# Attention on one Trainium2 core: the maxima's high parts and the row normalisation on ScalarE, the low parts and the turn one head later

## The chip, the cores and the metric

The kernel runs as one program on one core of a Trainium2 chip. The metric is the device time of one execution in microseconds, as a median of several executions. The core has TensorE (matrix products into the banks of PSUM), VectorE and ScalarE (elementwise work and reductions), GpSimd (elementwise work here, and the issue of gathers) and SyncE, whose queue issues most DMAs.

## The reference

The input `x` is 32 sequences of 256 rows of 128 numbers. Four blocks follow each other, each on a normalised `x` and added to it: a recurrent block, a mixture of experts, an attention, and the mixture of experts again. Only the attention is touched. Cut to what matters (16 heads of 8 numbers, rank 32):

```
x = x + attn_b(layernorm(x), ...)

qkv = x @ W_qkv                                  # q, k, v of 16 heads
ql = einsum('bhtd,hdr->bhtr', q, W_q_lsr)        # 8 -> 32 numbers per head
kl = einsum('bhsd,hdr->bhsr', k, W_k_lsr)
scores = einsum('bhtr,bhsr->bhts', ql * lsr_core[None, :, None, :], kl) * scale
attn = softmax(where(causal, scores, -inf), axis=-1)
y = einsum('bhts,bhsd->bhtd', attn, v)           # then @ W_o

layernorm(x) = (x - mean(x)) / sqrt(var(x) + 1e-5)
```

## The kernel before

The program runs stage after stage: the recurrent scan, the first mixture of experts, the attention, the second mixture of experts. The attention is the function `attention`; it works through the 32 sequences one by one, each in a *step* of 16 *heads* (`step(i, p)` on every engine, the sequence is `4 * i + p`). All engines run the same steps, each with its own list of instructions in a fixed order; semaphores hold them together. A step of sequence b does several things at once:

- for sequence b, per head: the transposed scores (`st_pass`, TensorE), their exponential twice, in f32 and rounded to f16 (`exps`, ScalarE, L2031 and L2034), the difference of the two (GpSimd, L1814, `att_pl`), and four heads later the product with v (`pv`, TensorE);
- for sequence b+1, per head: the scores (`s_pass`, TensorE) and the maximum of each row over three blocks of 128 columns (`maxima`, VectorE, L2128). The rows' maxima must be known before the exponentials of the next step;
- for sequence b+2: the projections q01, q23, k01, k23 and v, each a product (TensorE), a copy to `raw` (ScalarE, L2021 and L2023) and a low part (VectorE, L2120);
- for sequence b+3: the *front*: the outputs of the experts, which gathers have fetched, are added (L2084), statistics (L2089, L2093), the reciprocal standard deviation (ScalarE, `rstd_log` and `rstd`), the normalised rows `xn` (L2096), their transpose (L1834), and its split in two f16 parts (`x_high`, `x_low`);
- for sequence b-1: the division by the row sums, the output product and the residual.

How the maxima get into the scores: the maxima of a half (8 heads) are joined (`larger`, L2137), scaled and written as an f16 high part (`high`, L2142) and an f16 low part (`low`, L2146) into `mrow`; TensorE turns them (`turn_max`, L1892), VectorE casts the result to `mst` (`rows`, L2153), and four DMAs on SyncE's queue (`place`, L1732) copy two rows each into the query tile `qz`, next to the query's own numbers. The transposed scores of a half wait for all four copies (`m_in`). The first half of sequence b+1 is done in step b, in time for head 0 of the next step; the second half in the next step, in time for its head 8. Names ending in 0 are of the first half, in 1 of the second.

The tables ahead of the function say at which head each piece stands: `MAXI_SECOND_AT` and `MAXI_FIRST_AT` for the pieces of the maxima, `TURN_SECOND_AT` and `TURN_FIRST_AT` for the turns, `FRONT_DVE_AT`, `FRONT_ACT_AT`, `FRONT_PE_AT` for the front, `PROJ_..._AT` for the projections. Within one head VectorE does: pieces of the second half, the reduction, projection, tail, pieces of the first half, front. ScalarE does: exponentials, projection, tail, front. A piece that comes to an engine early waits there, and what stands behind it waits too. SyncE's queue has in a step: the load of b+3, the residual's load, the copies of the second half, the eight copies that spread the queries, two stores, and the copies of the first half of the next sequence.

## Time and profile before

| what | value |
|---|---|
| median of 3 runs (lowest, highest) | 2425.61 us (2422.84, 2427.11) |
| the profiled execution, its span | 2426.64 us, 2424.9 us |
| busy share of the span: TensorE, VectorE, ScalarE, GpSimd | 69%, 79%, 59%, 56% |
| attention stage, first and last high part (L2142) | 1164.6 to 1821.2 us |
| of 100 us of it (1300 to 1400): TensorE, VectorE, ScalarE, GpSimd busy | 86.05, 92.72, 79.88, 87.94 us |
| the same, TensorE's granted clock | 1.00 |

Busy times are unions of an engine's own instructions; matrix products overlap, and their ends are modelled. Neighbouring instructions of VectorE and ScalarE overlap too: the next one starts before the row of the one ahead has ended, so the distance of two starts is often shorter than a row's duration. Most of the program lies outside the attention (0 to about 1100 us and from about 1846 us).

### The profile page before, as it was taken

The page shows a single profiled execution, that of the slowest core. Times are in us where ns is not written, and L with a number is a line of the kernel's source. Part 1 is how long each engine was busy: PE and PEld are TensorE (multiplying, and loading weights), DVE is VectorE, ACT ScalarE, POOL GpSimd, SP SyncE. Part 2 cuts the span into 40 slices and gives each one's busy share as a digit, 9 for nine tenths or more (in the row PEclk, how much of TensorE's full clock was granted, in tenths as well). Part 3 has the DMA queues.
Part 4 walks back from the last instruction along what each step waited for, and adds up shares of the span by engine and source line. Part 5 has one row for each costly group of instructions (what it writes and reads, how often), then busy time and mean ns, then how long its engine had stood idle before and what let it go on. Part 6 is the DMA issues. An engine that isn't in the chain of part 4 may idle for free. (4 is left out here: it accounts for less than half of the span.)

```text
span 2424.9 us, 52034 instructions
## 1 busy us (share of the span) xinstructions
PE 1681.3 (69%) x16780; PEld 1360.4 (56%) x16780; DVE 1910.0 (79%) x4976; ACT 1430.6 (59%) x3721; POOL 1348.4 (56%) x1494
## 2 busy tenths in 40 slices
PE   4575766666645589993788888888886559999000
PEld 2454444545435278882577777777775437887000
DVE  7999999999978867773899999999984877777121
ACT  5676767676632357772577777777874226777000
POOL 3555555545520065543588888888872025553774
PEclk8777787878765589996899999999996559999555
DMA  1001000000231023341111112221213102333222
GB/s 28 14 14 27 14 27 14 27 14 26 83 103 56 2 69 81 82 76 48 34 52 51 53 52 55 54 55 50 55 30 114 35 14 75 80 82 72 73 79 57
DMA packets 188965, 122.58 MB, mean 51 GB/s; under 512 B 24320, under 2 KB 177824, under 8 KB 188704
## 3 DMA queue, kind: packets, MB, share of 16 engines
q1 hardware_dynamic: 154016, 75.18, 11.2%
q0 software_dynamic: 17408, 35.69, 6.5%
q10 hardware_dynamic: 17280, 8.40, 1.2%
q8 instruction: 144, 2.36, 0.4%
q14 instruction: 117, 0.96, 0.1%
HBM read 66.22 MB, written 44.04 MB: 45 GB/s over the span
## 5 line engine op out<-in xcount | busy, mean ns | idle before, releaser
L1039 POOL DMA_INDIRECT ffn_xs<-normed,ffn_tokeni x288 | 273.7, 950 | 481.8 <-DVE posi L1390 282.5
L1814 POOL TENSOR_TENSOR att_pl<-att_p,att_ph 128x384 f16<-128x384 f32 x512 | 463.1, 922 | 102.8 <-ACT att_ph L2034 93.7
L323 POOL TENSOR_TENSOR sq<-states,qS 128x256 f32<-128x256 f32 x256 | 250.6, 979 | 305.7 <-DVE states L733 303.7
L543 ACT ACTIVATE decayed<-states,alpha 128x64 f32<-128x64 f32 x1024 | 272.2, 336 | 177.5 <-DVE states L733 175.9
L2128 DVE TENSOR_REDUCE att_mx<-bank 128x3 f32<-128x384 f32 x512 | 276.2, 549 | 53.5 <-PE bank L1875 50.4
L379 PE MATMUL bank<-sq,ident 128*128 128x128 f32 x1024 | 250.2, 415 | 92.7 <-POOL sq L323 92.7
L2031 ACT ACTIVATE att_p<-bank 128x384 f32<-128x384 f32 x512 | 251.9, 492 | 101.0 <-PE bank L1908 75.8
L1224 ACT ACTIVATE ffn_h<-bank,b_cols 128x256 f32<-128x256 f32 x576 | 226.2, 474 | 130.2 <-PE bank L1134 118.6
L379 PEld LDWEIGHTS bank<-sq,ident 128*128 128x128 f32 x1024 | 221.0, 243 | 128.0 <-POOL sq L323 100.0
L2034 ACT ACTIVATE att_ph<-bank 128x384 f16<-128x384 f32 x512 | 253.0, 494 | 0.0
L1147 PE MATMUL bank<-w_h,ffn_hh 128*128 x1152 | 228.2, 224 | 16.0 <-DVE ffn_hl L1409 4.8
L1147 PE MATMUL bank<-w_h,ffn_hl 128*128 x1152 | 224.4, 220 | 2.2 <-issue 2.2
L1409 DVE TENSOR_TENSOR ffn_hl<-ffn_h,ffn_hh 128x512 f16<-128x512 f32 x288 | 205.3, 713 | 23.8 <-ACT ffn_hh L1233 5.7
L1147 PE MATMUL bank<-w_l,ffn_hh 128*128 x1152 | 221.6, 220 | 2.7 <-issue 2.6
L1874 PE MATMUL bank<-att_kp,att_qz 128*128 128x256 f16 (+1 forms) x1024 | 172.3, 251 | 17.4 <-DVE att_mx L2128 16.6
L1923 PEld LDWEIGHTS bank<-att_vx,att_ph 128*128 128x128 f16 x3072 | 178.3, 97 | 7.5 <-POOL att_pl L1814 1.5
L1923 PE MATMUL bank<-att_vx,att_ph 128*128 128x9 f16 x3072 | 177.9, 168 | 1.3 <-POOL att_pl L1814 1.3
L1923 PE MATMUL bank<-att_vx,att_pl 128*128 128x9 f16 x1536 | 162.9, 167 | 0.0
L1134 PE MATMUL bank<-ffn_xh,w_h 128*128 128x256 f16 x576 | 160.3, 278 | 0.5 <-issue 0.5
L1134 PE MATMUL bank<-ffn_xl,w_h 128*128 128x256 f16 x576 | 160.3, 278 | 0.0
L1134 PE MATMUL bank<-ffn_xh,w_l 128*128 128x256 f16 x576 | 160.2, 278 | 0.0
L1062 POOL DMA_INDIRECT ffn_yg<-slots,posi x128 | 120.9, 944 | 61.1 <-issue 61.1
(327 smaller groups left out, 5130.6 us busy)
## 6 DMA issues: line engine op xcount, KB each, us to landing
slots<-ffn_ys SPq DMA_DIRECT2D x144, 128.0 KB
ffn_x_all<-x SPq DMA_DIRECT2D x16, 512.0 KB, 4.7
normed<-ffn_xn ACTq DMA_DIRECT2D x32, 256.0 KB, 2.3
att_qz<-att_qp SPq DMA_DIRECT2D x256, 32.0 KB
ffn_xs<-normed,ffn_tokeni POOLq DMA_INDIRECT x288
xin<-in_x SPq DMA_DIRECT2D x64, 64.0 KB, 2.0
xres<-in_x SPq DMA_DIRECT2D x64, 64.0 KB, 2.0
x<-x SPq DMA_DIRECT2D x64, 64.0 KB, 1.8
```

Of the source, the lines that this page charges most:

```text
L323: nc.gpsimd.tensor_tensor(sq[:, t, :].rearrange("p (h i j) -> p h i j", h=HL, i=D), states[:, t, :].rearrange("p (h i j) -> p h i j", h=HL ...
L379: ins = nc.tensor.matmul(ps_a[:, P * n:P * n + P], ident[:, :], sv[:, :, j], start=(j == 0), stop=(j == D - 1))
L543: ins = nc.scalar.activation(decayed[:, 64 * h:64 * h + 64], states[:, (t - 1) % TC, 64 * h:64 * h + 64], ACT.Copy, scale=alpha[p][:, t, h ...
L1039: pool.indirect_dma_start(xs[j % AHEAD][:, r, :], None, A["normed"], bass.IndirectOffsetOnAxis(ap=tokeni[:, BR * j + r:BR * j + r + 1], ax ...
L1134: ins = nc.tensor.matmul(o, X.w1[w][:, bass.ds(e, 1), c, :].rearrange("p o d -> p (o d)"), x[b][:, :], start=(n == 0), stop=(n == 2))
L1147: ins = nc.tensor.matmul(ps_y[b][:, P * r:P * r + P], h[b][:, c, P * r:P * r + P], X.w2[w][:, bass.ds(e, 1), c, :].rearrange("p o d -> p ( ...
L1224: nc.scalar.activation(h32[b][:, c, :], bank[2 + 2 * b + c // 2][:, BS * (c % 2):BS * (c % 2) + BS], ACT.Relu, bias=X.b1[:, bass.ds(e, 1), c],
L1814: nc.gpsimd.tensor_tensor(pl[:, h % RP, :], p32[:, h % RP, :], ph[:, h % RP, :], ALU.subtract).then_inc(low_done, 1)
L1923: ins = mm(ps_y[p % 2][:, at_y:at_y + D + 1], pt[:, h % RP, o:o + P], vx[p][:, s, h, a, :], start=(n == 0), stop=(n == len(todo) - 1))
L2031: a(p32[:, h % RP, :], ps_st[h % 2][:, 0:SW], ACT.Exp, scale=2.0 ** (-2 * AS)).then_inc(exp_done, 1)
L2034: a(ph[:, h % RP, :], ps_st[h % 2][:, 0:SW], ACT.Exp, scale=2.0 ** (-2 * AS)).then_inc(high_done, 1)
L2128: v.tensor_reduce(mx[p % 2][:, h, :], ps_s[h % 2][:, 0:SW].rearrange("p (a n) -> p a n", n=P), AX_X, ALU.max).then_inc(max_done, 1)
```

## The change

The high parts of the maxima (`high0`, `high1`) go from VectorE to ScalarE (`maxi_high`): after the exponentials of head 9 for the first half, after those of head 0 for the second, ahead of the projection's copy of the same head. They get a semaphore of their own, `maxi_act`. The low parts stay on VectorE, one head later (head 10 instead of 9, head 1 instead of 0), the turns too (11 and 3 instead of 10 and 2), and the casts `rows` (12 and 4 instead of 11 and 3). The joins `larger` stay where they are.

The normalised rows go from VectorE to ScalarE: an `Identity` with the scale `rstd` and the bias `shift`, both one column per row, after the exponentials of head 11 instead of VectorE's head 12. VectorE makes `shift`, minus the mean times `rstd`, for both blocks in one instruction of two columns at head 11. The transposes and the load two sequences later now wait for ScalarE's semaphore.

```diff
-FRONT_DVE_AT = dict(add00=1, add01=1, add10=6, add11=6, stats0=8, stats1=8, aggr0=8, aggr1=8, xn0=12, xn1=12, x_low=15)
-FRONT_ACT_AT = dict(rstd_log=9, rstd=9, x_high=14)
+FRONT_DVE_AT = dict(add00=1, add01=1, add10=6, add11=6, stats0=8, stats1=8, aggr0=8, aggr1=8, shift=11, x_low=15)
+FRONT_ACT_AT = dict(rstd_log=9, rstd=9, xn0=11, xn1=11, x_high=14)
...
-MAXI_SECOND_AT = dict(larger1=0, high1=0, low1=0, rows1=3)
-MAXI_FIRST_AT = dict(larger0=9, high0=9, low0=9, rows0=11)
-TURN_SECOND_AT, TURN_FIRST_AT = 2, 10
+MAXI_SECOND_AT = dict(larger1=0, low1=1, rows1=4)
+MAXI_FIRST_AT = dict(larger0=9, low0=10, rows0=12)
+MAXI_ACT_AT = {0: 1, 9: 0}
+TURN_SECOND_AT, TURN_FIRST_AT = 3, 11
...
             def load(i, p):
...
-                    sp.wait_ge(front_dve, at(FRONT_DVE, b - 2, "xn1"))
+                    sp.wait_ge(front_act, at(FRONT_ACT, b - 2, "xn1"))
...
             def front(i, p):
...
-                pe.wait_ge(front_dve, at(FRONT_DVE, b, "xn1"))
+                pe.wait_ge(front_act, at(FRONT_ACT, b, "xn1"))
...
+                elif name.startswith("xn"):
+                    k = int(name[-1])
+                    act.wait_ge(front_dve, at(FRONT_DVE, b, "shift"))
+                    if not under(b, 1):
+                        act.wait_ge(front_pe, b)
+                    ins = a(xn[:, k, :], xin[p % 2][:, k, :], ACT.Identity, bias=shift[:, k:k + 1], scale=rstd[:, k:k + 1])
...
+            def maxi_high(i, p, n):
+                b = NBUF * i + p
+                act.wait_ge(maxi_dve, at(MAXI, b, f"larger{n}"))
+                if not under(b, 1):
+                    act.wait_ge(maxi_pe, 2 * b + n - 1)
+                a(mrow[n][:, :, :, 3 * D], mx[p % 2][:, HH * n:HH * n + HH, 0:3:2].rearrange("p h k -> p k h"), ACT.Copy,
+                  scale=-(2.0 ** (-2 * AS))).then_inc(maxi_act, 1)
...
                     exps(i, p, h)
+                    if MAXI_ACT_AT.get(h) == 1:
+                        maxi_high(i, p, 1)
+                    elif MAXI_ACT_AT.get(h) == 0 and later(i, p, 1):
+                        maxi_high(*later(i, p, 1), 0)
...
-                elif name.startswith("xn"):
+                elif name == "shift":
                     dve.wait_ge(front_act, at(FRONT_ACT, b, "rstd"))
-                    ins = v.tensor_scalar(xn[:, k, :], xin[p % 2][:, k, :], mv[:, k, 0:1], rstd[:, k:k + 1],
-                                          ALU.subtract, ALU.mult)
+                    ins = v.scalar_tensor_tensor(shift[:, :], mv[:, :, 0], -1.0, rstd[:, :], ALU.mult, ALU.mult)
...
-                elif name[:-1] == "high":
-                    dve.wait_ge(maxi_dve, at(MAXI, b, f"larger{n}"))
-                    if not under(b, 1):
-                        dve.wait_ge(maxi_pe, 2 * b + n - 1)
-                    ins = v.tensor_scalar(mrow[n][:, :, :, 3 * D], m[:, :, 0:3:2].rearrange("p h k -> p k h"),
-                                          -(2.0 ** (-2 * AS)), None, ALU.mult)
                 elif name[:-1] == "low":
-                    dve.wait_ge(maxi_dve, at(MAXI, b, f"high{n}"))
+                    dve.wait_ge(maxi_act, 2 * b + n + 1)
```

What the change does to the lists of instructions is shown at three places. The line numbers of the changed kernel are shifted by up to 21.

On VectorE, the start of a step: `att_mx<-att_mx` is the join larger1, `att_mrow` the high and low parts, TENSOR_REDUCE the reduction of a head, `att_xin` the adds, `att_qp` the low part of q01, `att_mst` the cast. Before:

```order
L2137 TENSOR_TENSOR att_mx<-att_mx 128x8
L2142 TENSOR_SCALAR att_mrow<-att_mx 128x16
L2146 SCALAR_TENSOR_TENSOR att_mrow<-att_mx,att_mrow 128x16
L2128 TENSOR_REDUCE att_mx<-bank 128x3 x2
L2084 SCALAR_TENSOR_TENSOR att_xin<-att_yg,gates,att_xin 128x128 x2
L2128 TENSOR_REDUCE att_mx<-bank 128x3
L2120 SCALAR_TENSOR_TENSOR att_qp<-att_raw,q_low,bank 128x512
L2153 CAST att_mst<-bank 128x512
L2128 TENSOR_REDUCE att_mx<-bank 128x3 x2
```

The changed kernel, at the same place:

```order
L2157 TENSOR_TENSOR att_mx<-att_mx 128x8
L2148 TENSOR_REDUCE att_mx<-bank 128x3
L2160 SCALAR_TENSOR_TENSOR att_mrow<-att_mx,att_mrow 128x16
L2148 TENSOR_REDUCE att_mx<-bank 128x3
L2105 SCALAR_TENSOR_TENSOR att_xin<-att_yg,gates,att_xin 128x128 x2
L2148 TENSOR_REDUCE att_mx<-bank 128x3
L2140 SCALAR_TENSOR_TENSOR att_qp<-att_raw,q_low,bank 128x512
L2148 TENSOR_REDUCE att_mx<-bank 128x3
L2167 CAST att_mst<-bank 128x512
```

The high parts are gone, the low parts stand behind the first reduction instead of ahead of it, and the cast behind the fourth reduction instead of the third.

On VectorE, heads 9 to 12 of the same step: `att_kp` is the low part of k23. Before:

```order
L2128 TENSOR_REDUCE att_mx<-bank 128x3
L2137 TENSOR_TENSOR att_mx<-att_mx 128x8
L2142 TENSOR_SCALAR att_mrow<-att_mx 128x16
L2146 SCALAR_TENSOR_TENSOR att_mrow<-att_mx,att_mrow 128x16
L2128 TENSOR_REDUCE att_mx<-bank 128x3
L2120 SCALAR_TENSOR_TENSOR att_kp<-att_raw,k_low,bank 128x512
L2128 TENSOR_REDUCE att_mx<-bank 128x3
L2153 CAST att_mst<-bank 128x512
L2128 TENSOR_REDUCE att_mx<-bank 128x3
L2096 TENSOR_SCALAR att_xn<-att_xin,att_mv,att_rstd 128x128 x2
```

The changed kernel, at the same place:

```order
L2148 TENSOR_REDUCE att_mx<-bank 128x3
L2157 TENSOR_TENSOR att_mx<-att_mx 128x8
L2148 TENSOR_REDUCE att_mx<-bank 128x3
L2140 SCALAR_TENSOR_TENSOR att_kp<-att_raw,k_low,bank 128x512
L2160 SCALAR_TENSOR_TENSOR att_mrow<-att_mx,att_mrow 128x16
L2148 TENSOR_REDUCE att_mx<-bank 128x3
L2117 SCALAR_TENSOR_TENSOR att_shift<-att_mv,att_rstd 128x2
L2148 TENSOR_REDUCE att_mx<-bank 128x3
L2167 CAST att_mst<-bank 128x512
```

The low parts have moved behind the reduction of head 10 and the low part of k23; the cast has moved behind one reduction more; the shift stands behind the reduction of head 11, and the two normalisations are gone.

On ScalarE, heads 9 and 10: `att_p` and `att_ph` are a head's exponentials, `att_raw` the copy of k23, `att_lnv` and `att_rstd` the reciprocal standard deviation. Before:

```order
L2031 ACTIVATE att_p<-bank 128x384
L2034 ACTIVATE att_ph<-bank 128x384
L2023 ACTIVATE att_raw<-bank,k_const 128x512
L1998 ACTIVATE att_lnv<-att_mv,att_eps 128x2
L2001 ACTIVATE att_rstd<-att_lnv 128x2
L2031 ACTIVATE att_p<-bank 128x384
L2034 ACTIVATE att_ph<-bank 128x384
```

The changed kernel, at the same place:

```order
L2047 ACTIVATE att_p<-bank 128x384
L2050 ACTIVATE att_ph<-bank 128x384
L2039 ACTIVATE att_mrow<-att_mx 128x16
L2031 ACTIVATE att_raw<-bank,k_const 128x512
L2000 ACTIVATE att_lnv<-att_mv,att_eps 128x2
L2003 ACTIVATE att_rstd<-att_lnv 128x2
L2047 ACTIVATE att_p<-bank 128x384
L2050 ACTIVATE att_ph<-bank 128x384
```

The high parts (`att_mrow<-att_mx`) stand between head 9's exponentials and the copy of k23.

## Rows read from the trace of the kernel before

**Rows 1.** TensorE's timeline, one step: start us, us, engine, line, operation [idle before <-releaser]

```profile
1403.60 0.28 PE L1905 MATMUL bank<-att_qz,att_kp 128*128 128x256 f16 x1 [0.17 <-issue]
...
1403.78 0.27 PE L1908 MATMUL bank<-mask_st,identb 128*128 128x256 bf16 x1
...
1404.05 0.27 PE L1875 MATMUL bank<-mask_ts,identb 128*128 128x256 bf16 x1
...
1409.81 0.28 PE L1860 MATMUL bank<-att_xh,wq_h 128*128 128x256 f16 x1 [0.37 <-DVE att_mst L2153]
...
1410.47 0.27 PE L1905 MATMUL bank<-att_qz,att_kp 128*128 128x256 f16 x1
...
1418.69 0.40 PE L1892 MATMUL bank<-ident,att_mrow 128*128 128x128 f16 x4 [1.02 <-DVE att_mrow L2146]
...
1422.52 0.44 PE L1834 MATMUL bank<-ident,att_xn 128*128 128x128 f32 x2 [0.80 <-DVE att_xn L2096]
...
1424.65 0.28 PE L1905 MATMUL bank<-att_qz,att_kp 128*128 128x256 f16 x1 [0.16 <-issue]
```

**Rows 2.** The DMA queue's timeline, same step: the copies of the turned maxima.

```profile
1420.85 2.70 SPq L1732 DMA_DIRECT2D att_qz<-att_mst  x4
```

**Rows 3.** The DMA queue's timeline, a later step: the same copies.

```profile
1505.05 3.01 SPq L1732 DMA_DIRECT2D att_qz<-att_mst  x4
```

**Rows 4.** TensorE's timeline, the start of that later step.

```profile
1509.24 0.28 PE L1905 MATMUL bank<-att_qz,att_kp 128*128 128x256 f16 x1 [0.55 <-DMA att_qz<-att_mst]
```

**Rows 5.** VectorE's timeline, the step of the first group.

```profile
1404.76 0.86 DVE L2142 TENSOR_SCALAR att_mrow<-att_mx 128x16 f16<-128x16 f32 x1
1405.66 0.86 DVE L2146 SCALAR_TENSOR_TENSOR att_mrow<-att_mx,att_mrow 128x16 f16<-128x16 f32 x1
1406.40 1.01 DVE L2128 TENSOR_REDUCE att_mx<-bank 128x3 f32<-128x384 f32 x2
1407.33 0.69 DVE L2084 SCALAR_TENSOR_TENSOR att_xin<-att_yg,gates,att_xin 128x128 f32<-128x128 f32 x2
...
1411.32 0.55 DVE L2128 TENSOR_REDUCE att_mx<-bank 128x3 f32<-128x384 f32 x1
...
1417.27 0.16 DVE L2137 TENSOR_TENSOR att_mx<-att_mx 128x8 f32<-128x8 f32 x1
1417.46 0.91 DVE L2142 TENSOR_SCALAR att_mrow<-att_mx 128x16 f16<-128x16 f32 x1
1418.40 0.23 DVE L2146 SCALAR_TENSOR_TENSOR att_mrow<-att_mx,att_mrow 128x16 f16<-128x16 f32 x1
...
1418.97 0.73 DVE L2120 SCALAR_TENSOR_TENSOR att_kp<-att_raw,k_low,bank 128x512 f16<-128x512 f16 x1
...
1420.14 0.68 DVE L2153 CAST att_mst<-bank 128x512 f16<-128x512 f32 x1
...
1421.21 1.26 DVE L2096 TENSOR_SCALAR att_xn<-att_xin,att_mv,att_rstd 128x128 f32<-128x128 f32 x2
```

**Rows 6.** ScalarE's timeline, the same step.

```profile
1404.46 0.50 ACT L2031 ACTIVATE att_p<-bank 128x384 f32<-128x384 f32 x1
1404.83 0.51 ACT L2034 ACTIVATE att_ph<-bank 128x384 f16<-128x384 f32 x1
...
1417.21 0.69 ACT L2023 ACTIVATE att_raw<-bank,k_const 128x512 f16<-128x512 f32 x1
```

**Rows 7.** ScalarE's groups by form, 1200 to 1800 us: busy, mean ns | idle before.

```profile
L2023 ACT ACTIVATE att_raw<-bank,k_const 128x512 f16<-128x512 f32 x58 | 40.0, 689 | 10.6 <-PE bank L1860 10.6
...
L2039 ACT ACTIVATE att_yT<-bank 128x256 f32<-128x256 f32 x29 | 11.1, 384 | 0.0
```

**Rows 8.** GpSimd's timeline, the same step.

```profile
1404.65 1.78 POOL L1814 TENSOR_TENSOR att_pl<-att_p,att_ph 128x384 f16<-128x384 f32 x2 [0.42 <-ACT att_ph L2034]
...
1418.46 0.97 POOL L1798 DMA_INDIRECT att_yg<-slots,att_place_of  x1
```

**Rows 9.** GpSimd's groups, 1200 to 1800 us.

```profile
L1814 POOL TENSOR_TENSOR att_pl<-att_p,att_ph 128x384 f16<-128x384 f32 x457 | 414.1, 922 | 62.7 <-ACT att_ph L2034 54.1
```

More of the change, by code:

```diff
@@ L1639, in attention @@
         xn = sb("xn", [P, TB, E])
+        shift = sb("shift", [P, TB])
         xh, xl = ([sb(f"{n}{p}", [P, T], F16) for p in range(2)] for n in ("xh", "xl"))
@@ L1662, in attention @@
         stats_seen = sem("stats_seen")
-        (ready, cleared, front_dve, front_act, front_pe, proj_pe, proj_act, proj_dve, maxi_dve, maxi_pe, tail_dve, tail_pe,
+        (ready, cleared, front_dve, front_act, front_pe, proj_pe, proj_act, proj_dve, maxi_dve, maxi_act, maxi_pe, tail_dve, tail_pe,
          tail_act, s_ps, max_done, st_ps, exp_done, high_done, low_done, pv_done) = (
             sem(n) for n in ("ready", "cleared", "front_dve", "front_act", "front_pe", "proj_pe", "proj_act", "proj_dve",
-                             "maxi_dve", "maxi_pe", "tail_dve", "tail_pe", "tail_act", "s_in_psum", "max_done",
+                             "maxi_dve", "maxi_act", "maxi_pe", "tail_dve", "tail_pe", "tail_act", "s_in_psum", "max_done",
                              "st_in_psum", "exp_done", "high_done", "low_done", "pv_done"))
@@ L2045, in _ @@
                     proj(name, 0, p)
+            act.wait_ge(ready, 2 + 2 + 2 * NBUF)
+            maxi_high(0, 0, 0)
             for name in FRONT_ACT:
                 front(name, 0, 2)
-            act.wait_ge(ready, 2 + 2 + 2 * NBUF)
             def step(i, p):
```

## The prediction

> **What bounds the kernel now.** I read the share of each engine first, then one steady step of the attention stage in the timelines of TensorE, the DMA queue, VectorE, ScalarE and GpSimd, from one start of a step to the next. VectorE is the fullest engine there (the small table), but a full engine is not yet the path, so the step is followed by its releases. Times below, where they carry a plus sign, count from the start of the step, the first score matmul of head 0, at 1403.60; the next one starts at 1424.65, so a step is 21.05 us [rows 1].
>
> What starts a step is a landing. The fourth and last copy of the row of maxima is issued by 1420.85 + 2.70 = 1423.55, and the step starts 1.10 us later [rows 1, 2]. The profile calls TensorE's last wait there "issue", but in one later step it names the wait: 0.55 us for the DMA of att_mst, with the issues over at 1505.05 + 3.01 = 1508.06 and the matmul at 1509.24, 1.18 later [rows 3, 4]. Back from there: the copies are issued as soon as the cast of the turned maxima is done (1420.14 + 0.68 = 1420.82), the cast stands behind the turn at 1418.69, and the turn waited 1.02 us for the low parts (1418.40 to 1418.63) [rows 1, 5]. So from the turn to the next step there are 5.96 us: 1.45 to the cast, 4.51 from the cast to the landing.
>
> From the start of the step to the turn VectorE is the path: larger1, high1 (1404.76) until 1405.62, low1 until 1406.52, two reductions, the two adds at 1407.33, and the cast for which TensorE's second query projection waits 0.37 us (1409.81); then the reduction of head 5 at 1411.32, and on to larger0 at 1417.27, the high parts (0.91) and the low parts (0.23) [rows 1, 5]. From head 5 to larger0 the change leaves the order as it is, so that stretch, 5.95 us, is kept.
>
> **The change part by part, in one step.** VectorE loses both normalisations (1.26 us together at 1421.21) and both high parts (0.86 and 0.91), and gains one shift of 128x2 [rows 5]: nearly 3 us less work. None of that counts unless it lies between the landing and the turn, or between the turn and the landing.
>
> Start of the step (before: head 5's reduction at +7.72). By then everything of the step before is done, as TensorE waits for the landing, so I begin at the start itself. The score signal of head 0 comes at 1403.78 + 0.27, or +0.45, the one for its maxima at 1404.05 + 0.27, +0.72 [rows 1]. The first reduction runs +0.76 to +1.23 (0.47, as the pair of 1.01 holds an overlap). ScalarE takes its two exponentials from +0.49, 0.37 apart, the second ending 0.51 later, at about +1.36 [rows 6]; the high parts follow beside its end and are ready at about +1.45. Their cost has no row of this form: 128x16 lies between nothing and the 0.384 us of a 128x256 copy [rows 7]; I take 0.2, near the fixed part. Then low1 is ready at +1.47, but GpSimd starts its subtraction of head 0 at about +1.41 (an estimate: 0.05 behind its exponential), and one takes 0.89 (two run together 1.78) [rows 8]. In the row of before low1 ran from 1405.66 to 1406.52, over exactly the second of these subtractions (until 1406.43), while the other low parts, at 1418.40, met none and took 0.23 [rows 5, 8]. So I let low1 wait until +2.3. The second reduction follows until +2.77. The adds (0.69 for two) read two SBUF tiles like low1, and GpSimd's next subtraction lasts until about +3.2; waiting for it they end at +3.7, else at +3.4. After that VectorE is the path: reduction 0.47, the first query's low part 0.65 (such a piece is 0.73 with 0.08 of overlap), reduction 0.47, cast; the turn itself is one head later but waits for nothing now. The cast ends at +5.97, the query projection starts at +6.03 (before: +6.21), and 0.66 + 0.72 us later head 5's maxima are there: +7.45, against +7.72. Gain 0.27, or 0.57 if the adds do not wait.
>
> A rule of the Trainium skill speaks against the change at this place: by SBUF — State Buffer, section "Who interferes with whom", a VectorE instruction with two SBUF inputs contends with a GpSimd instruction that reads SBUF, and the later one waits for the whole of the other. The low1 row agrees (0.86 us against 0.23). By the rule the adds wait too (gain 0.27); by the row alone only low parts do (gain 0.57).
>
> The turn of the first half (before: 1.42 us from larger0 at 1417.27 to the turn). Now ScalarE writes the high parts behind larger0 (1417.46) until about 1417.69, and only then the key projection's copy, which before began at 1417.21: 0.69 us, until 1418.38 [rows 6]. VectorE's low parts stand behind the key's low part, which waits for that copy: 1418.42, and 0.65 us later, 1419.07, the low parts; the turn is 0.29 behind their start, as now: 1419.36 instead of 1418.69. Loss 0.67. GpSimd is issuing a gather from 1418.46 to 1419.43, so no subtraction is in the way of low0 [rows 8].
>
> From the turn to the landing (before 5.96). VectorE does a reduction (until 1419.65), then the shift; GpSimd's subtraction follows the gather, from 1419.43 to about 1420.35, so the shift may wait until about 1420.45 or take 0.2. The reduction of head 12 can't start before 1419.36 + 0.23 (the turn; its 0.40 is with its tail) + 0.72 + 0.04 = 1420.35, so the shift's wait costs 0 to 0.12. Then 0.47, then the cast: 1.46 to 1.58 behind the turn, before 1.45. The queue's 2.70 and the landing's 1.10 are unchanged. Loss 0.01 to 0.13.
>
> At no cost: the normalisation on ScalarE. One 128x128 piece lies between the 0.384 of 128x256 and the 0.689 of 128x512 with a bias column; I take 0.45, twice, 0.9 us [rows 7]. From the turn (1418.69) to the transposes of the new rows (1422.52, 0.80 of it waiting) TensorE did three heads and a projection in 3.03 us; four heads take some 4.0, and 5.96 are there until the landing [rows 1]. Those 2 us hide it; without them it costs at most 0.9 a step. The loads that now wait for ScalarE's normalisation are those of two batches on, a step behind it.
>
> Sum of a step: between -0.57 + 0.67 + 0.01 = +0.11 and -0.27 + 0.67 + 0.13 = +0.53; middle 0.32. With the structure above there are 30 steps (the last two have no projection; there the low parts follow at once, perhaps 1 us back): 30 x 0.32 - 1 = +9 us. The profiled execution took 2426.64 us (span 2424.9), 1.03 above the median of the runs shown: 2425.61 + 9 = 2435 us.
>
> **The rivals.**
>
> *Ports do not meet.* Low1 and the adds find no subtraction running. Then low1 ends at +1.57, the second reduction waits for head 1's maxima (+1.50) and the chain reaches the query projection at +5.3: gain 0.91, the sum of a step -0.91 + 0.67 + 0.01 = -0.23, in all -7: 2419 us. For it: the margin by which the subtraction is first is only 0.06 us. Against it: both wait for the same exponential, and ScalarE's high parts come after it.
>
> *VectorE's relief counts in full.* If the start of a step does not hang on the landing, the next limit is GpSimd: in the 600 us of steady steps it waited 54.1 us for ScalarE [rows 9], so its own work is 91% of a step, and 1.9 us could go from each of the 28 steps with gathers: -53, 2373 us. For it: VectorE's digits on the page are nines, and every longer wait of TensorE is for VectorE. Against it: the landing at the same distance in both steps read.
>
> *The low parts of the first half meet a subtraction* (slower still). Low0 begins at 1419.07, 0.36 us ahead of the end of the gather's issue. If the copy or the key's low part is later by that much, it waits for a whole subtraction, as low1 did, some 0.8 us, the turn and all behind it with it: 0.32 + 0.8 = 1.12 a step, +33: 2459 us. It decides at a delay of 0.36 us.
>
> *The halves cancel:* gain and loss within 0.16 of each other in a step, within 5 us in all: 2426 us.
>
> **How the numbers follow.** About 0.2%, 4.9 us, is what a measurement of this kernel can tell from no change. Forecast (both ports' waits at least in part, +5 to +16 us) 0.41, cancelled 0.19, ports do not meet 0.17, relief in full 0.10, low parts meet a subtraction 0.13. Slower by over 0.2% is the forecast and the third rival, less a little that falls within it: 0.52; faster is the ports and the relief: 0.27; the same 0.21. The range leaves out the relief in full and most of the third rival's upper half: 2412 to 2456; the forecast's own is 2429 to 2442.
>
> **What would show it.** Right: the start of a step still 1.1 us behind the last copy's issue; TensorE waiting at the start of the step for 1.5 to 2 us; the turn some 1.9 us behind larger0, before 1.42; low1 at about 0.9 us; key copy at ScalarE directly behind the high parts. Wrong: GpSimd busy without a gap (relief in full), low1 at 0.2 us and the second query projection before +5.6 (ports), low0 at 0.9 us (third rival), or a step in which TensorE waits for the normalised rows for longer than now.

## The result: 2453.51 us, slower by 1.15%

The changed kernel took 2453.51 us (median of 6 runs, 2453.03 to 2454.73), the kernel before, run beside it, 2426.16 us (6 runs): a ratio of 1.0115, 95% interval 1.0102 to 1.0128. The prediction said slower, 2435 us. The direction held and the time lies in the wide range, but the loss is 27.3 us where 9 was forecast, three times as much, and above the forecast's own range (2429 to 2442). So the reasons matter more than the sign.

The profiled execution took 2453.76 us (span 2452.0). From the first start of a step to the last (31 steps) it took 674.0 us, before 649.3: 24.7 of the 27 us are in the attention's steps. An ordinary step now takes 21.59 us instead of 21.05. Here is one, first TensorE's timeline, in the columns of [rows 1], to be held against them:

```profile
1609.92 0.28 PE L1907 MATMUL bank<-att_qz,att_kp 128*128 128x256 f16 x1 [1.48 <-DMA att_qz<-att_mst]
...
1616.19 0.28 PE L1862 MATMUL bank<-att_xh,wq_h 128*128 128x256 f16 x1 [1.06 <-DVE att_mst L2167]
...
1625.53 0.40 PE L1894 MATMUL bank<-ident,att_mrow 128*128 128x128 f16 x4 [0.79 <-DVE att_mrow L2160]
...
1627.85 0.41 PE L1836 MATMUL bank<-ident,att_xn 128*128 128x128 f32 x2
...
1631.51 0.28 PE L1907 MATMUL bank<-att_qz,att_kp 128*128 128x256 f16 x1 [1.48 <-DMA att_qz<-att_mst]
```

The step runs from 1609.92 to 1631.51. TensorE waits for the landing at both ends, for 1.48 us, and the new rows are transposed (1627.85) 3.66 us ahead of the next start without any wait: the normalisation on ScalarE is hidden. The second query projection still waits for VectorE's cast, 1.06 us where it was 0.37. VectorE in the same step, answering to [rows 5]:

```profile
1608.74 0.41 DVE L2120 TENSOR_TENSOR att_xl<-bank,att_xh 128x256 f16<-128x256 f32 x1
1609.07 2.32 DVE L2157 TENSOR_TENSOR att_mx<-att_mx 128x8 f32<-128x8 f32 x1
1611.31 0.55 DVE L2148 TENSOR_REDUCE att_mx<-bank 128x3 f32<-128x384 f32 x1
1611.78 0.57 DVE L2160 SCALAR_TENSOR_TENSOR att_mrow<-att_mx,att_mrow 128x16 f16<-128x16 f32 x1
1612.23 0.55 DVE L2148 TENSOR_REDUCE att_mx<-bank 128x3 f32<-128x384 f32 x1
1612.69 1.25 DVE L2105 SCALAR_TENSOR_TENSOR att_xin<-att_yg,gates,att_xin 128x128 f32<-128x128 f32 x2
...
1617.60 0.56 DVE L2148 TENSOR_REDUCE att_mx<-bank 128x3 f32<-128x384 f32 x1 [0.29 <-PE bank L1877]
...
1623.56 0.16 DVE L2157 TENSOR_TENSOR att_mx<-att_mx 128x8 f32<-128x8 f32 x1
1623.80 0.56 DVE L2148 TENSOR_REDUCE att_mx<-bank 128x3 f32<-128x384 f32 x1
1624.59 0.75 DVE L2140 SCALAR_TENSOR_TENSOR att_kp<-att_raw,k_low,bank 128x512 f16<-128x512 f16 x1 [0.23 <-ACT att_raw L2031]
1625.25 0.22 DVE L2160 SCALAR_TENSOR_TENSOR att_mrow<-att_mx,att_mrow 128x16 f16<-128x16 f32 x1
...
1625.81 0.15 DVE L2117 SCALAR_TENSOR_TENSOR att_shift<-att_mv,att_rstd 128x2 f32<-128x2 f32 x1
1626.55 0.56 DVE L2148 TENSOR_REDUCE att_mx<-bank 128x3 f32<-128x384 f32 x1 [0.58 <-PE bank L1877]
```

The row to stop at is the second. The join of the second half's maxima (larger1), eight columns, takes 2.32 us, and 0.16 us as larger0 in the same step. The column of waits shows nothing there, since the engine counts as busy while it is held. GpSimd shows why; these are its single rows:

```profile
1608.59 0.96 POOL L1800 DMA_INDIRECT att_yg<-slots,att_place_of  x1
1609.57 0.92 POOL L1816 TENSOR_TENSOR att_pl<-att_p,att_ph 128x384 f16<-128x384 f32 x1
1610.43 0.92 POOL L1816 TENSOR_TENSOR att_pl<-att_p,att_ph 128x384 f16<-128x384 f32 x1
1611.35 0.91 POOL L1816 TENSOR_TENSOR att_pl<-att_p,att_ph 128x384 f16<-128x384 f32 x1
```

The subtractions of the heads 14, 15 and 0 follow one another, and the join ends at 1609.07 + 2.32 = 1611.39, 0.04 behind the end of the second (1610.43 + 0.92). In the kernel before the same join (the line is L2137 there) came 0.97 us behind the start of its step:

```profile
1404.57 0.16 DVE L2137 TENSOR_TENSOR att_mx<-att_mx 128x8 f32<-128x8 f32 x1
```

There GpSimd had been waiting for the exponentials of the last head of the step before (the 0.42 us of [rows 8]); the join began 0.08 us ahead of that head's subtraction, and nothing held it. So VectorE, with less to do, reached the join 1.8 us earlier relative to the start of the step, 0.85 us ahead of it, and met the subtractions that it used to come behind. Grouped over 1200 to 1800 us, by form, the join's mean went from 175 ns (x57) to this:

```profile
L2157 DVE TENSOR_TENSOR att_mx<-att_mx 128x8 f32<-128x8 f32 x55 | 65.8, 1196 | 0.0
```

Last, TensorE's clock. The steps are not all alike: some of the 30 take 21.8 to 22.2 us. Two windows of 4 us at the starts of two successive steps, and the long stretch below them: busy times and numbers of instructions of TensorE, its weight loads, VectorE, ScalarE and GpSimd, then the granted clock, the share of DMA and GB/s:

```profile
1587.70:1592.00 4.30, 4.24 (x42) 3.38 (x43) 4.08 (x6) 2.51 (x7) 4.00 (x6) 0.60 0.27 80
1609.90:1614.00 4.10, 4.08 (x71) 3.83 (x72) 4.10 (x7) 3.44 (x10) 3.79 (x6) 1.00 0.27 82
1200.00:1800.00 600.00, 510.43 (x7851) 454.83 (x7851) 527.72 (x1101) 479.85 (x1231) 501.99 (x572) 0.96 0.19 50
```

The mean of 0.60 is a mixture of the full level and the lower one, half of it. In the first of these steps one and the same product takes 0.27 us before the clock falls and 0.42 us after:

```profile
1587.94 0.27 PE L1910 MATMUL bank<-mask_st,identb 128*128 128x256 bf16 x1
...
1588.83 0.42 PE L1910 MATMUL bank<-mask_st,identb 128*128 128x256 bf16 x1
```

The kernel before has 1.00 over the same long stretch. In the changed kernel 12 of the 30 steps begin like the first window; the wait ahead of both windows is the same 1.48 us, and no row tells why one lost the clock and the other did not.

### The profile page after: what moved, and what is told of

It reads as the page before. It is cut to its first block and busy times, and to the rows that moved or that the text cites. A ratio compares the mean times of both kernels' runs of the same rounds, so it can differ in the third digit from the quotient of the medians.

```text
span 2452.0 us, 52129 instructions
## 1 busy us (share of the span) xinstructions
PE 1694.0 (69%) x16780; PEld 1364.7 (56%) x16780; DVE 1899.5 (77%) x4880; ACT 1457.0 (59%) x3849; POOL 1345.1 (55%) x1494
## 5 line engine op out<-in xcount | busy, mean ns | idle before, releaser
L2148 DVE TENSOR_REDUCE att_mx<-bank 128x3 f32<-128x384 f32 x512 | 281.6, 551 | 79.0 <-PE bank L1877 72.1
L2047 ACT ACTIVATE att_p<-bank 128x384 f32<-128x384 f32 x512 | 257.5, 503 | 74.8 <-PE bank L1910 69.4
L2050 ACT ACTIVATE att_ph<-bank 128x384 f16<-128x384 f32 x512 | 260.5, 509 | 0.0
L1907 PE MATMUL bank<-att_qz,att_kp 128*128 128x256 f16 x512 | 143.4, 280 | 52.1 <-DMA att_qz<-att_mst 47.6
```

The lines of the kernel that those rows point to most:

```text
L2047: a(p32[:, h % RP, :], ps_st[h % 2][:, 0:SW], ACT.Exp, scale=2.0 ** (-2 * AS)).then_inc(exp_done, 1)
L2050: a(ph[:, h % RP, :], ps_st[h % 2][:, 0:SW], ACT.Exp, scale=2.0 ** (-2 * AS)).then_inc(high_done, 1)
L2148: v.tensor_reduce(mx[p % 2][:, h, :], ps_s[h % 2][:, 0:SW].rearrange("p (a n) -> p a n", n=P), AX_X, ALU.max).then_inc(max_done, 1)
```

## Experiments

All ratios are to the kernel before, run beside each. The theory after the result: an ordinary step loses what the first half's turn loses, as the start's gain is eaten by the held join; the clock costs the rest. Against it: that one of the two parts (normalisation, maxima) carries everything by itself, or that ScalarE's longer chain does.

**The normalisation alone** (maxima as in the kernel before).

```diff
-... xn0=12, xn1=12, x_low=15)            # VectorE
+... shift=11, x_low=15)
-FRONT_ACT_AT = dict(rstd_log=9, rstd=9, x_high=14)
+FRONT_ACT_AT = dict(rstd_log=9, rstd=9, xn0=11, xn1=11, x_high=14)
```

> Only the normalisation moves: shift on VectorE, the rows on ScalarE at head 11; high, low, turns and casts as in the kernel before. Theory A (the path is landing, VectorE's chain to the turn, turn to landing; the loss sits in the order around the turn of the first half): no loss here, the turn stays 1.42 us behind larger0 and the landing 5.96 behind the turn; VectorE is free earlier at the end of a step, so the step is 19.6 to 21.1 us instead of 21.05, in all 0 to -40 us, 2386 to 2426, depending on what the join and the high and low parts of the second half lose to GpSimd's subtractions. Rival B (ScalarE's 0.9 us per step of normalisation is what costs): 2440 us or more, with ScalarE late at head 12.

Measured: 2542.27 us, 1.0488 (1.0470 to 1.0505), far slower than both parts together. The same join is held longer still; VectorE's row, then GpSimd's beside it:

```profile
1367.24 3.19 DVE L2143 TENSOR_TENSOR att_mx<-att_mx 128x8 f32<-128x8 f32 x1
```

```profile
1367.74 2.65 POOL L1815 TENSOR_TENSOR att_pl<-att_p,att_ph 128x384 f16<-128x384 f32 x3
```

It ends 0.04 behind the third subtraction. High and low parts, adds and cast follow late, and steps take 24.3 us or more. TensorE's granted clock over 1200 to 1800 us is 0.93, so a part of the loss may be the clock. Taking 1.26 us of work in each step from VectorE made the kernel 117 us slower.

**The maxima alone** (normalisation on VectorE, as before).

```diff
-MAXI_FIRST_AT = dict(larger0=9, high0=9, low0=9, rows0=11)
+MAXI_FIRST_AT = dict(larger0=9, low0=10, rows0=12)
... (and the second half, the turns and ScalarE's high parts, as changed)
```

> Only the maxima move: high parts on ScalarE, low parts, turns and casts one head later; the rows are normalised on VectorE as before. Theory A: the turn again 1.97 us behind larger0, a step of 21.4 to 21.6 us, 2435 to 2445 us, with fewer steps at half TensorE clock than in the changed kernel because TensorE waits for the rows at head 13 and so less at the step's start. Rival B: as the kernel before, 2426 us, since ScalarE has only 0.5 us more per step.

Measured: 2459.32 us, 1.0141 (1.0124 to 1.0158), slower than expected and 6 us slower than with the normalisation moved too. Here the join is free in most steps (0.16), but each of VectorE's two normalisations meets a subtraction (0.93 and 0.95 us; in [rows 5] the two took 1.26), and TensorE waits for them twice as long as before (0.80, [rows 1]); VectorE's row, then TensorE's:

```profile
1433.43 1.80 DVE L2110 TENSOR_SCALAR att_xn<-att_xin,att_mv,att_rstd 128x128 f32<-128x128 f32 x2
```

```profile
1435.29 0.44 PE L1835 MATMUL bank<-ident,att_xn 128*128 128x128 f32 x2 [1.65 <-DVE att_xn L2110]
```

The parts do not add: 1.0488 and 1.0141 apart, 1.0115 together. In the rows above, each shifts the moment at which one of VectorE's operations meets GpSimd.

**The join as a reduction.** The changed kernel, with the maxima in four columns, so that the join is a reduction over two neighbouring ones, with a single input.

```diff
-ins = v.tensor_tensor(m[:, :, 0], m[:, :, 0], m[:, :, 1], ALU.max)
+ins = v.tensor_reduce(m[:, :, 0], m[:, :, 1:3], AX_X, ALU.max)
... (the heads' maxima go to columns 1 to 3, high and low parts read 0 and 3)
```

> The changed kernel, with the join of the maxima as a reduction over two neighbouring columns (one input) instead of a maximum of two tiles. Theory A: the join of the second half, held up to 2.32 us by GpSimd's subtractions, takes 0.2 us; the first reduction of a step starts at +0.8 instead of +1.4 us and head 5's at +7.2 to 7.45 instead of 7.68: 0.25 to 0.5 us a step, and the two steps of over 23 us go: 2437 to 2445 us. Rival D (the next port wait takes its place, low1 or the adds): 2450 us or more.

Measured: 2449.12 us, 1.0101 (1.0084 to 1.0117). The join takes 161 ns on average, at the same place: as a maximum of two tiles it is held, as a reduction it is not. (The Trainium skill, SBUF — State Buffer, section "Who interferes with whom", states that a reduction never contends with GpSimd on trn2; the six kernels with this join agree, at 161 ns each, and where it began inside a running subtraction, five times in each of them, it took at most 0.17 us.) That it is the second input which holds an operation is not shown: the high parts have one tile as input, and in the kernel before they took 0.86 and 0.91 us over a subtraction [rows 5], 0.20 us without one. But the step is 21.53 us, 0.06 less. The low parts that follow are now held instead, 0.88 us in place of 0.57 (over both halves 547 ns on average, where the changed kernel has 415):

```profile
L2160 DVE SCALAR_TENSOR_TENSOR att_mrow<-att_mx,att_mrow 128x16 f16<-128x16 f32 x55 | 30.1, 547 | 5.2 <-ACT att_mrow L2039 5.1
```

**The normalisation alone, with that join.** The first experiment with the reduction in it.

```diff
 (the normalisation alone, as above)
-ins = v.tensor_tensor(m[:, :, 0], m[:, :, 0], m[:, :, 1], ALU.max)
+ins = v.tensor_reduce(m[:, :, 0], m[:, :, 1:3], AX_X, ALU.max)
... (the columns of the maxima as above)
```

> The kernel with only the normalisation moved, with the join as a reduction with one input. Theory J (its 117 us came from the join of the second half, held 3.2 us by GpSimd's subtractions at the start of every step, and from TensorE waiting there and running at half clock after it): the join takes 0.2 us, a step 21 to 22.3 us instead of 24.4, 2425 to 2465 us. Rival K (the shift's and the rows' own waits on ScalarE, 1.04 us each in that run, are the cost): 2510 us or more.

Measured: 2483.14 us, 1.0240 (1.0225 to 1.0256), between the ranges of the two theories: some 60 us less by the ratios, half of what that kernel had lost. A part of that may be the clock, 0.97 over 1200 to 1800 us where the first experiment had 0.93. In the join's place the high parts are held now, VectorE's next operation, with one input: 1942 ns on average; that this is the half which stays was not tested by itself.

```profile
L2148 DVE TENSOR_SCALAR att_mrow<-att_mx 128x16 f16<-128x16 f32 x52 | 101.0, 1942 | 1.8
```

**The low parts of the first half ahead of the key's low part.** This takes away the wait on which the loss of 0.67 rested.

```diff
 maxima(*later(i, p, 1), h)
+if MAXI_FIRST_AT["low0"] == h: maxi("low0", *later(i, p, 1))
 ... proj("k23") and the rest of head 10
-if MAXI_FIRST_AT[name] == h:
+if MAXI_FIRST_AT[name] == h and name != "low0":
```

> The changed kernel with one thing moved: on VectorE the low parts of the first half stand ahead of the key projection's low part in head 10, not behind it. Theory A: the turn comes 1.1 us behind larger0 instead of 1.97; the cast of the turn moves about 0.45 us away from it, as the key's low part now stands between; a step of 21.2 instead of 21.6 us, 2441 us, and up to 26 us less (2428) if the cast does not move. Rival C (the loss is GpSimd's port and the clock at the start of the step alone): no change, 2453 us.

Measured: 2452.75 us, 1.0110 (1.0093 to 1.0127): no gain. The turn comes 0.8 us earlier, but the cast stands behind the reduction of head 12, whose scores now wait for ScalarE's exponentials of head 10:

```profile
1363.04 0.28 PE L1907 MATMUL bank<-att_qz,att_kp 128*128 128x256 f16 x1 [0.64 <-ACT att_ph L2050]
```

Two chains of about equal length end there, one through VectorE and one through ScalarE (high parts, key's copy, the two for the standard deviation, exponentials). So the loss of the first half has two causes side by side: with one removed, the other holds the cast at the same place.

**The cast one head earlier**, alone, and then together with the join as a reduction and the low parts ahead of the key's low part.

```diff
-MAXI_FIRST_AT = dict(larger0=9, low0=10, rows0=12)
+MAXI_FIRST_AT = dict(larger0=9, low0=10, rows0=11)
```

> The changed kernel with one number changed: the cast of the first half's turn stands in head 11 again, ahead of the reduction of head 12. Theory A': what the changed kernel loses behind the turn is that its cast stands behind head 12's reduction, which TensorE can only feed after the turn. The cast comes 0.45 us behind the turn instead of 1.5, the landing and with it the step 1.0 us earlier: 20.6 us a step, 2424 us or a little less, if the ports take nothing. Rival H (a port wait takes its place: the join of the second half now lies nearer to the step's start and is held there by GpSimd's subtractions): 2445 us or more.

> Three edits to the changed kernel together: the low parts of the first half ahead of the key projection's low part, the cast in head 11, and the join as a reduction with one input. Theory A': turn at +14.8, cast at about +15.8, a step of 20.2 to 20.8 us, no join over 0.3 us: 2405 to 2425 us. Rival I (ScalarE, whose exponentials of head 10 come behind the high parts, is the limit whatever stands on VectorE): 2445 us.

Measured: 2480.43 us, 1.0224 (1.0209 to 1.0240), and 2480.16 us, 1.0232 (1.0216 to 1.0247). In both kernels the cast came earlier as meant, the step starts earlier, and what meets GpSimd is then held longer: the join 3.18 us in the first; in the second, where the join is not held, the low parts of the second half, behind three subtractions without a gap (VectorE's row, then GpSimd's):

```profile
1401.16 2.12 DVE L2160 SCALAR_TENSOR_TENSOR att_mrow<-att_mx,att_mrow 128x16 f16<-128x16 f32 x1 [0.50 <-ACT att_mrow L2039]
```

```profile
1400.53 2.66 POOL L1816 TENSOR_TENSOR att_pl<-att_p,att_ph 128x384 f16<-128x384 f32 x3
```

**The first half as before**, the rest as changed.

```diff
-MAXI_FIRST_AT = dict(larger0=9, low0=10, rows0=12)
+MAXI_FIRST_AT = dict(larger0=9, high0=9, low0=9, rows0=11)
-MAXI_ACT_AT = {0: 1, 9: 0}
-TURN_SECOND_AT, TURN_FIRST_AT = 3, 11
+MAXI_ACT_AT = {0: 1}
+TURN_SECOND_AT, TURN_FIRST_AT = 3, 10
... (high0 is VectorE's again, low0 waits for it)
```

> The changed kernel with one part undone: the high parts of the first half are VectorE's again, with the low parts directly behind them at head 9, the turn at head 10 and the cast at head 11, as in the kernel before; the second half and the normalisation stay as changed. Theory A, the first half's 0.56 us between larger0 and the turn is what the ordinary step lost: turn 1.42 us behind larger0, ordinary step 21.0 us, in all 2433 to 2438 us. Theory B, what follows the turn waits for ScalarE's exponentials as in e3_low0_first, so that the step stays near 21.6 us: 2448 to 2455 us. Theory C, an earlier cast moves the start of the step against GpSimd's subtractions as in e6_cast_only, and the join of the second half is held over 3 us: 2465 to 2485 us.

Measured: 2501.01 us, 1.0343 (1.0327 to 1.0359), theory C and worse. The turn is 1.43 us behind larger0 again, as meant; the join is held 3.18 us in nearly every step, and steps take 23.3 us or more.

**GpSimd gives way.** The kernel with the three edits together (cast, low parts ahead, reduction), and GpSimd's subtraction of head 0 waits for the low parts of the second half.

```diff
+if h == 0: pool.wait_ge(maxi_dve, at(MAXI, b, "low1"))
 pool.wait_ge(high_done, b * H + h + 1)
 nc.gpsimd.tensor_tensor(pl[...], p32[...], ph[...], ALU.subtract)
```

> The kernel of e7_cast_low_reduce (joins as reductions, low parts of the first half ahead of the key's low part, its cast one head earlier) with one wait more: GpSimd's subtraction of head 0 stands until the low parts of the second half are written. Theory P, the low parts were held 2.12 us because GpSimd's next subtraction takes the port at every boundary: now they take about 0.2 us at +1.84, the adds come 1.2 to 1.9 us earlier, steps of 20.2 to 20.8 us instead of 21.86, in all 2410 to 2445 us. Theory G, GpSimd itself has no time to give: its subtraction of head 0 starts 0.7 us later, every later one with it, and the step stays at 21.9 us or above, 2480 us or more.

Measured: 2431.03 us, 1.0046 (1.0031 to 1.0062): from 1.0232, by one added wait on the engine in the way. Ordinary steps take 20.92 us (before this edit 21.87), under the 21.05 of the kernel before. The low parts still take 1.25 us, over the subtractions of heads 14 and 15; these did not wait. Some steps of 22 to 24 us remain.

**One subtraction earlier.** The same wait ahead of head 15's.

```diff
-if h == 0: pool.wait_ge(maxi_dve, at(MAXI, b, "low1"))
+if h == H - 1 and later(i, p, 1): pool.wait_ge(maxi_dve, at(MAXI, b + 1, "low1"))
```

> The kernel of e9_yield with the same wait one subtraction earlier: GpSimd's subtraction of head 15, not that of head 0 behind it, stands until the low parts of the second half are written (in e9_yield these still took 1.25 us at +1.84, over the end of GpSimd's run of the heads before). Theory P: the low parts take 0.2 to 0.25 us, the adds and the cast of the second half come about 1.0 us earlier, the step is 19.9 to 20.3 instead of 20.92 us, in all a ratio to the kernel before of 0.983 to 0.995. Theory S, there the landing is no longer what TensorE waits for at the start, as ScalarE runs without a gap over the end of the step: an earlier cast then buys little, the step stays at 20.6 to 20.9 us and the ratio at 1.000 to 1.005.

Measured: 2421.68 us, 1.0019 (1.0010 to 1.0028). The low parts take 0.38, shorter, though not the 0.2 to 0.25 of theory P; an ordinary step takes 20.72 to 20.93, as theory S had it, though not for its reason. The wait goes to the two adds, which now begin within the subtractions held back (VectorE's rows, then GpSimd's):

```profile
1424.29 0.38 DVE L2162 SCALAR_TENSOR_TENSOR att_mrow<-att_mx,att_mrow 128x16 f16<-128x16 f32 x1 [0.51 <-ACT att_mrow L2041]
...
1425.34 1.40 DVE L2107 SCALAR_TENSOR_TENSOR att_xin<-att_yg,gates,att_xin 128x128 f32<-128x128 f32 x2 [0.24 <-DMA att_yg<-slots,att_place_of]
```

```profile
1424.75 1.83 POOL L1818 TENSOR_TENSOR att_pl<-att_p,att_ph 128x384 f16<-128x384 f32 x2 [0.18 <-DVE att_mrow L2162]
```

Three steps take 24.2 us: in them the adds wait 1.70 to 2.08 us for the gathered rows, where the step shown has 0.24.

**The clock.** The changed kernel with 12 more products at the end of each of TensorE's steps, into columns that nothing reads; they fill the wait for the landing.

```diff
+if nxt:
+    for n in range(12):
+        mm(ps_y[p % 2][:, 288:512], X.ident16[:, :], ..., start=True, stop=True)
```

> The changed kernel with 12 products of 128x224 added at the end of each step on TensorE, into columns of a bank that nothing reads: they fill some 1.2 of the 1.5 us in which TensorE waits for the landing. Theory F (after that wait the clock falls in about four steps of ten and such a step costs 0.5 us more): no step with half-speed products, the ordinary step unchanged at 21.6 us, 5 to 9 us less than the changed kernel: 2445 to 2448. Rival G (the longer steps come from gathers or from the ports, not from the clock): the longer steps stay, 2453 us or more.

Measured: 2445.76 us, 1.0082 (1.0068 to 1.0095), 8 us less than the changed kernel by these ratios. The ordinary step is still 21.59. Of the longer ones four are left: the first (22.20), one of 21.93, and two of 22.51 and 23.20, in which larger0 took 0.72 and 0.95 us. The granted clock is whole:

```profile
1200.00:1800.00 600.00, 529.84 (x8239) 474.42 (x8239) 532.99 (x1111) 482.37 (x1246) 505.34 (x577) 1.00 0.19 51
```

**Three together.** The changed kernel with the join as a reduction, GpSimd giving way at head 0, and the filler.

```diff
-ins = v.tensor_tensor(m[:, :, 0], m[:, :, 0], m[:, :, 1], ALU.max)
+ins = v.tensor_reduce(m[:, :, 0], m[:, :, 1:3], AX_X, ALU.max)
... (the columns of the maxima as above)
+if h == 0: pool.wait_ge(maxi_dve, at(MAXI, b, "low1"))
+... 12 filler products
```

> The changed kernel with three edits together: joins as reductions (one input), GpSimd's subtraction of head 0 behind the low parts of the second half, and 12 filler products at the end of each of TensorE's steps, whose results nothing reads. Theory P: the low parts of the second half take 0.2 instead of the 0.88 us of e4_larger_reduce, the second query projection comes 0.6 us earlier, the ordinary step is 20.9 instead of 21.53 and the filler keeps the longer ones away: about 2420 to 2428 us, level with the kernel before. Theory Q, the wait passes on once more: the subtraction that was kept back meets the two adds (1.25 to 1.9 us), the step stays at 21.5 us and only the filler's gain is left, about 2440 us.

Measured: 2415.12 us, 0.9985 (0.9976 to 0.9994): level with the kernel before, or better by less than the 0.2% that tells. Nearly every step takes 20.77 us, the cast of the second half begins at +4.70 (changed kernel +5.53), and the low parts are free:

```profile
1442.39 0.23 DVE L2166 SCALAR_TENSOR_TENSOR att_mrow<-att_mx,att_mrow 128x16 f16<-128x16 f32 x1 [0.23 <-ACT att_mrow L2045]
...
1447.69 0.56 DVE L2154 TENSOR_REDUCE att_mx<-bank 128x3 f32<-128x384 f32 x1 [0.28 <-PE bank L1879]
...
1453.64 0.16 DVE L2163 TENSOR_REDUCE att_mx<-att_mx 128x8 f32<-128x16 f32 x1
```

TensorE's rows of the same step, its start, the turn and the next start:

```profile
1440.84 0.28 PE L1909 MATMUL bank<-att_qz,att_kp 128*128 128x256 f16 x1 [0.32 <-DMA att_qz<-att_mst]
...
1455.62 0.40 PE L1896 MATMUL bank<-ident,att_mrow 128*128 128x128 f16 x4 [0.80 <-DVE att_mrow L2166]
...
1461.60 0.28 PE L1909 MATMUL bank<-att_qz,att_kp 128*128 128x256 f16 x1 [0.31 <-DMA att_qz<-att_mst]
```

Here the prediction's terms can be read one by one. Head 5's reduction stands at +6.85, a gain of 0.87 over the kernel before where the changed kernel has 0.04; from there to larger0 it is 5.95, from larger0 to the turn 1.98, from the turn to the landing 5.98, all as in the changed kernel. So the loss of the first half is still there, and what the changed kernel lost besides lay at the start of the step. The filler alone left the ordinary step as it was, and the reduction alone took 0.06 us off it; GpSimd's wait alone was not run in the changed kernel.

## Why the prediction was right in sign and wrong in size

By its own terms, in the step shown:

- **Start of the step, the term that failed.** Predicted: head 5's reduction at +7.15 to +7.45, a gain of 0.27 to 0.57. Measured: 1617.60 - 1609.92 = +7.68, a gain of 0.04. The failed step is "By then everything of the step before is done, as TensorE waits for the landing, so I begin at the start itself". The join had been started by then, but it was held until 1611.39, so that the first reduction began at +1.39 and not at +0.76. I weighed the ports for the low parts and the adds, not for the operation ahead of both. Nor did I see that the high parts in [rows 5] were held too: their 0.86 and 0.91 us lie over subtractions, and without one they take 0.20. The adds' wait was there (1.25 us for two, before 0.69), the low parts' was shorter (0.57).
- **Head 5 to larger0.** Predicted 5.95, measured 1623.56 - 1617.60 = 5.96.
- **Larger0 to the turn.** Predicted 2.09, measured 1625.53 - 1623.56 = 1.97, before 1.42: a loss of 0.55 for 0.67. The low parts stood behind the key's low part, and that waited for the copy behind the high parts (0.27 us on ScalarE; I took 0.2). But it was only one of two chains, as the edit with the low parts moved ahead showed.
- **Turn to landing.** Predicted 5.97 to 6.09, measured 5.98. The shift took 0.15 and was not held.
- **Sum.** -0.04 + 0.01 + 0.55 + 0.02 = 0.54 us, one hundredth above the upper end of my 0.11 to 0.53. I took the middle, 0.32: with the start's gain gone, 30 steps cost 16 us and not 9.
- **The clock, not in the sum at all.** I read that TensorE would wait 1.5 to 2 us at the start, and counted it as slack. The filler gives 8 us back by filling it.
- **What is left,** some 3 us of the 27.3: in two steps, of 23.44 and 23.36 us, larger0 itself was held (0.72 and 0.94 us; the kernel before has one such hold, 0.95 us, in a step of 21.36), and outside the steps the program took 2.4 us more, whose cause stays open.
- **At no cost,** the normalisation: 0.89 us for two blocks on ScalarE, as estimated, and 3.66 us of room behind it. On the path it cost nothing; through the phase it decides what meets what, as the two halves of the change apart show.

The rivals: low0 took 0.22 us, so "the low parts of the first half meet a subtraction" did not come, though 2459 was the nearer number. That the time lies in the wide range is in part luck: its upper end (2456) was there for this rival. "Ports do not meet" fell at the join; its price came near, though: with most of the holds at the start taken away, the last experiment gained 0.87 us there, where this rival had 0.91. "Relief in full" fell too: with the holds lifted at one place after another the step went to 20.7 us, not to GpSimd's own work.

On the size of a hold the runs go beyond the rule as the prediction used it. The join waited through two subtractions here and three in another kernel, 2.32 and 3.19 us, where one takes 0.92. The Trainium skill, SBUF — State Buffer, section "Who interferes with whom", has the later instruction wait for the whole of the other, which the prediction took as one subtraction; the measurement decides.

## What to carry to other kernels

Where one engine's instructions are held by another's, as VectorE's here by GpSimd's row of subtractions, moving work off the first does not simply shorten its list: it moves the moments at which the two meet, and the hold goes to the next operation that reaches the row. Look at the operation directly ahead of the stretch that you cost, and ask in which gap of the neighbour it stood. What helped here was to write the small operation on the path as a reduction and to let the neighbour, which has time, wait for it; one input alone did not keep the high parts free; and a wait of TensorE that looks like slack is to be priced by the granted clock behind it.

## What the runs showed of the hardware that I had not expected

A small VectorE operation can be held over several GpSimd instructions: the join, with two SBUF inputs, 2.32 us over two and 3.19 us over three, against 0.16 us free; the high parts, with one, 3.02 us in most steps of the kernel with the normalisation and the reduction, against 0.20 us. In the changed kernel the second subtraction begins 0.06 us before the row of the first has ended and the join stays held; the third does not begin before the end of the second, and the join is through. That it is let in where GpSimd leaves a gap is my reading of these rows, and was not tested by itself. It can't be the whole: in the kernel before, the high parts of the second half were through at 1405.62, 0.05 us behind the end of the subtraction from 1404.65, though the next one had begun at 1405.52. One thing stays open: the join's row begins 0.5 us ahead of the first subtraction, during the issue of a gather, and is not done by then, though the low parts of the first half ran through such an issue in 0.22 us. In the changed kernel 26 joins begin within such an issue, 0.48 us into it, and all are held; 26 low parts begin 0.50 us into one, and none is. Open too is why 12 starts of a step lost TensorE's clock and 18 did not; the two that were read had the same wait ahead of them.
